# Five of sixteen score heads of the second attention layer go through ScalarE and GpSimd instead of VectorE

## The chip, the cores and the metric

One Trainium2 chip, eight cores. Each core runs the same program on two of sixteen sequences; nothing passes between cores. The metric is the device time of the slowest core, in microseconds (us). Engines are named PE (TensorE; its weight loads are PEld), DVE (VectorE), ACT (ScalarE), POOL (GpSimd) and SP (the engine that issues the DMAs). Every engine works through its own instruction list in order.

## The reference

Six stages act on x of 16 sequences x 256 tokens x 128 channels, each a layer norm, an operation and a residual add:

```python
x = x + 0.5 * _L0_ffn_ref(_layernorm(x), ...)     # 8 experts, top 2, squared relu, hidden 256
x = x + _L0_attn_ref(_layernorm(x), ...)          # 16 heads, rotary, null key, causal
x = x + 0.5 * _L0_ffn_ref(_layernorm(x), ...)
x = x + 0.5 * _L1_ffn_ref(_layernorm(x), ...)     # 8 experts, top 2, relu, hidden 512
x = x + _L1_attn_ref(_layernorm(x), ...)          # 16 heads, causal, additive table
x = x + 0.5 * _L1_ffn_ref(_layernorm(x), ...)
```

The change lies in the second attention layer. There the scores get a table that depends on the head and on the distance of query and key:

```python
att = jnp.einsum('bhtd,bhsd->bhts', q, k) / np.sqrt(D)
att = att + bias[None]                  # bias[h, t, s] = table[t - s, h]
att = jnp.where(causal[None, None], -jnp.inf, att)
att = jax.nn.softmax(att, axis=-1)
```

## The kernel before

Each core holds two sequences, called streams S0 and S1, with own SBUF tiles and four own PSUM banks each (`s.ps[:, 0..3, :]`). For each engine and stage there is a generator that yields between steps (`ffn_pe`, `attn_act`, ...). The order in which one engine takes the steps of the two streams, and of some preparation work, is written out as a string of digits in `TURNS` ("0" is the next step of S0, "1" of S1, "2" and "3" preparation work such as splitting the weights into a high and a low part); `in_turn` follows it. So each engine's list is fixed ahead of time, and a step whose semaphore isn't there holds all behind it on that engine, of either stream.

The attention of the second layer, for one stream, 16 heads h:

- PE transposes keys and queries (L528), ACT copies them to SBUF (L626).
- Maxima: PE computes scores with queries as rows into bank h % 4 (L538, L539). DVE adds the table `table_q` and takes the row maximum in one custom instruction per half (L726, two a head, with a small copy L723 ahead of each pair of heads).
- After every eight heads DVE places the negative maxima in the query staging tile (L736, L738, `place_maxima`); PE transposes that once more (L548) and ACT copies it (L630, `q2T`).
- Scores: PE computes them transposed, keys as rows, already less the maximum (L566, L567), into the bank that `BANK[h]` names: banks 1, 2, 3 in turn for h up to 13. PE waits until the bank's earlier head was read.
- DVE adds the table: `w.biased[:, h % NB, :] = s2 + table_k`, in two instructions of 256 and 128 columns (L790, L791). NB = 3 buffers, so head h also waits for the exponential of head h - 3.
- ACT takes the exponential of 384 columns from `biased` (L646) into `probs`.
- Values: after every four heads PE multiplies with V (L510, 16 matmuls, `values(j)`), a head's scores and values being issued so that `values(j)` stands behind the scores of head 4j + 7.
- ACT copies the sums (L597, `copy_sums`, ahead of head 14 and at the end), PE transposes them (L578), DVE divides (L801, L803), PE projects (L583, L588), DVE adds x (L808).

In the first attention layer (`f.null`), ACT's exponential reads PSUM, and POOL masks the probabilities (`keep`); DVE has no table to add there. POOL has no step in the second layer's attention behind the staging of the keys' low part (L487).

Names of the steps in what follows: M0 to M15 are DVE's maxima of a stream, B0 to B15 its table adds, E0 to E15 ACT's exponentials.

Of the kernel before, what the change touches and what calls it, by code (L numbers as in the profile page):

```python
# [11 lines left out]
ALU = mybir.AluOpType  # L12
# [9 lines left out]
P = 128  # L22
D = 128
T = 256
# [17 lines left out]
NULLS_AFTER = 5  # L42

VALUES_LAG = 4
HC = T + P
KQ = 3 * HD

NPR, NJ, NB = 4, 4, 3

BANK = (2, 3, 1, 2, 3, 1, 2, 3, 1, 2, 3, 1, 2, 3, 0, 2)  # L50
NEG = -1.0e30
# [19 lines left out]
class Link:  # L71
# [5 lines left out]
    def __call__(self, instruction):  # L77
# [5 lines left out]

TURNS = {
    "vector": (
        "003333003333333021103030010003033200120021011010011111101111000111000011000110000000000011011111111111111111"
        "000000100100110000000100100101011101110111011100001100010010010100010110110000100001111010111100110110010011"
        "000111000101000000110010100011101001111111111000111101011111110110011000001000010101000100110001010110011101"
        "011011011111111111"),
    "scalar": (  # L90
        "202022222020000100000003013000013111011313011113101111131000000131111111000000000000000000100011111111111011"
        "111101101001000001000000010001011110111111011111100100000000010000100010100101010100100001111011110011000101"
        "111111111111110111100000000001000100011111001101111101111100100000100000010000100001010010101010011001111111"
        "1101111111111111"),
    "gpsimd": (
        "010020102212100000211211121200002200000222112111101112100001110100000000120011000110011111111111000010000011"
        "001011111111"),
    "tensor": (
        "000000000100002000000010100000000010100110111011111101111110111111111111101000010000001001100010100001100011"
        "011000101001100110010001011011101111101110111011011011001000100000000100010000000000001010010111111110011111"  # L100
        "011111111111101101100010000000000000001000000100001000101001010011101000100011000000000110111110111101111110"
        "111111001110101111100011111001111011110001100001000111101001000000110110010101111111111100011110111001111001"
        "110010010100000100001000000000100000001100000010010010101011001101010101101110111110001111100001101111111111"
        "11111111111111111"),
}


# [252 lines left out]
def ffn_dve(nc, dve, s, g, f, link, n, c):  # L360
# [86 lines left out]
    for j in range(f.nj + 1):  # L447
# [3 lines left out]
        if j and by_vector(f, j - 1):  # L451
# [13 lines left out]

ATTN_SEMS = ("proj_psum proj_copied rotary_step qkv_ready hi_staged lo_staged slots_clear stage_ready null_prod null_score "
             "kq_psum kq_copied s1_full s1_read slot_step slots_ready max_psum q2_ready s2_full s2_biased p_raw "
             "p_ready pv_done o_copied ob_psum null_in null_exp fin_step rows_biased att_ready aT_psum aT_ready out_psum")
HALF_HEADS = H // 2


def heads(x):
# [21 lines left out]
def attn_pe(nc, pe, s, g, f, n, b):  # L494
    w, mm, tr = s.attn, nc.tensor.matmul, nc.tensor.transpose

    def values(j):

        if f.null:
            pe.wait_ge(s.p_ready, 2 * (j + 1))  # L500
        else:
            pe.wait_ge(s.p_raw, H * b + HPS * (j + 1))
        if j == SETS // 2:

            pe.wait_ge(s.p_raw if f.null else s.s2_biased, max(h for h in range(H) if BANK[h] == 1) + 1)
        for t, (lo, hi) in enumerate(((0, T), (T, HC))):
            for r in range(HPS):
                h = j * HPS + r
                o = s.ps[SLOT * r:SLOT * (r + 1), j // 2, j % 2 * T + t * P:(j % 2 + 1) * T]
                i = mm(o, w.v[:, t, h, :], w.probs[:, h // 2 % NPR, h % 2, lo:hi], start=t == 0, stop=t == 1)  # L510
        i.then_inc(s.pv_done, 1)

    yield from norm_pe(nc, pe, s, g, n)
    yield
    pe.wait_ge(s.xT_ready, n + 1)
    for t in range(ST):
        mm(s.ps[:, 1 + t, 0:3 * D], s.norm.xT[:, t * P:(t + 1) * P], f.wqkv[:, :], start=True, stop=True).then_inc(s.proj_psum, 1)  # L517
# [12 lines left out]
    for h in range(H):  # L530
        yield
        if h == 0:
            pe.wait_ge(s.kq_copied, 4 * b + 4)
        if h >= 4:
            pe.wait_ge(s.s1_read, H * b + h - 4 + 1)
        j, r = divmod(h, HPS)
        rows, o = slice(SLOT * r, SLOT * r + KQ), s.ps[:, h % 4, :]
        mm(o[:, 0:P], w.qT[rows, j, 0:P], w.kT[rows, j, 0:P], start=True, stop=True)  # L538
        mm(o[:, P:HC], w.qT[rows, j, P:T], w.kT[rows, j, 0:T], start=True, stop=True).then_inc(s.s1_full, 1)  # L539

    for half in range(2):
        yield
        pe.wait_ge(s.slots_ready, 2 * b + half + 1)
        pe.wait_ge(s.s1_read, H * b + H - 3 + half)
        for jj in range(2):
            for t in range(ST):
                at = jj * T + t * P
                i = tr(s.ps[:, half, at:at + P].bitcast(fp32r), stage_set(w.q_stage, t, 2 * half + jj), g.ident_r[:, :])  # L548
        i.then_inc(s.max_psum, 1)
    for h in range(H):  # L550
        yield
        if h == 0:
            pe.wait_ge(s.q2_ready, 2 * b + 1)
            pe.wait_ge(s.s1_read, H * b + H)
        if BANK[h] == 1 and 1 not in BANK[:h] or h == HALF_HEADS:
            pe.wait_ge(s.q2_ready, 2 * b + 2)
        if BANK[h] == 0:

            pe.wait_ge(s.o_copied, 2 * b + 1)
        earlier = [x + 1 for x in range(h) if BANK[x] == BANK[h]]  # L560
        if earlier:

            pe.wait_ge(s.p_raw if f.null else s.s2_biased, earlier[-1])
        j, r = divmod(h, HPS)
        rows, o = slice(SLOT * r, SLOT * r + KQ + 2), s.ps[:, BANK[h], :]
# [24 lines left out]


def attn_act(nc, act, s, g, f, n, b):
    w = s.attn

    def copy_sums(half):
        act.wait_ge(s.pv_done, SETS * b + SETS // 2 * (half + 1))
        nc.scalar.copy(w.oT[:, 2 * half:2 * half + 2, :], s.ps[:, half, :].rearrange("p (j t) -> p j t", t=T)).then_inc(s.o_copied, 1)  # L597

    yield from norm_act(nc, act, s, n)
    if f.null:  # L600
# [30 lines left out]
    for h in range(H):  # L631
# [5 lines left out]
        if f.null:  # L637
            act.wait_ge(s.s2_full, h + 1)
            src = s.ps[:, BANK[h], 0:HC]
        else:  # L640
            act.wait_ge(s.s2_biased, h + 1)
            src = w.biased[:, h % NB, :]
        if h % 2 == 0 and pair >= NPR:

# [2 lines left out]
        if h == 1 and f.null:  # L647
            yield
            act.wait_ge(s.null_in, 1)
            nc.scalar.activation(w.null_p[:, :], w.null_d[:, :], ACT.Exp).then_inc(s.null_exp, 1)  # L650
    yield
    copy_sums(1)
    yield
# [4 lines left out]
def attn_pool(nc, pool, s, g, f, n, b):  # L658
    w, v = s.attn, nc.gpsimd

    def keep(pair):
# [3 lines left out]
        for at in (0, T):  # L665
            d = w.probs[:, pair % NPR, :, at:at + P]
            i = v.affine_select(out=d, in_=d, pattern=[[0, 2], [1, P]], compare_op=ALU.is_ge, fill=0.0, base=0, channel_multiplier=-1)
        i.then_inc(s.p_ready, 1)

    yield from norm_pool(nc, pool, s, g, n)  # L670

# [31 lines left out]
    if f.null:  # L703
        for pair in range(PAIRS):
            yield
            keep(pair)
            if pair == NULLS_AFTER:

                yield
                pool.wait_ge(s.null_exp, 1)  # L710
                v.tensor_tensor(w.nulls[:, :, :, :],
                                f.v_null[:, :].rearrange("p (h d) -> p h d", d=HD).unsqueeze(1).broadcast_to([P, ST, H, HD]),
                                w.null_p[:, :].rearrange("p (t h) -> p t h", h=H).unsqueeze(3).broadcast_to([P, ST, H, HD]),
                                ALU.mult)


def attn_dve(nc, dve, s, g, f, n, b):
# [64 lines left out]
        v.tensor_tensor(w.null_d[:, :], w.null_s[:, :], w.top[:, :, :].rearrange("p t h -> p (t h)"), ALU.subtract).then_inc(s.null_in, 1)  # L782
    else:
        for h in range(H):
            yield
            dve.wait_ge(s.s2_full, H * b + h + 1)
            if h >= NB:
# [387 lines left out]
```

## Time and profile before

| | |
|---|---|
| runs | 313.53 us median of 3 (313.18 to 313.73) |
| profiled execution | 312.55 us; its slowest core (5) spans 310.8 us, so 1.75 us lie around the span |
| spans of the cores | 307.2 to 310.8 us, mean granted PE clock 0.835 to 0.840 |
| busy in the span of core 5 | PE 264.6, PEld 224.2, DVE 233.3, ACT 192.4, POOL 135.4 us |
| chain that ended last | PE 58%, DVE 21%, ACT 6%, issue 5%, POOL 5%, DMA 2% |

A granted clock of 1.0 is PE's 2.4 GHz, 0.5 its 1.2 GHz. Busy time is a union of the instructions' intervals, and a matmul's end is modelled. The first attention layer lies at about 55 to 107 us, the second at about 183 to 262 us, with the two streams some way apart; the rest is the expert stages.

### The profile page before, as it was taken

How to read it: one execution, taken by the hardware profiler on the slowest of the kernel's cores; microseconds unless marked ns; L12 is line 12 of the kernel's file. 1: busy time of each engine (PE TensorE's matmuls, PEld its weight loads, DVE VectorE, ACT ScalarE, POOL GpSimd, SP SyncE). 2: the span in 40 equal slices, each digit the busy share in tenths (PEclk: the TensorE clock that was granted, in tenths of full speed). 3: DMA queues.
4: the chain of work that ended last, by engine and by line, in shares of the span. 5: the costliest groups of instructions: out<-in, count | busy, mean ns of one | idle time of the engine just before them, and what ended most of it. 6: DMA issues, size and time to landing. Idle time of an engine off the chain costs nothing.

```text
span 310.8 us, 5990 instructions; the slowest of 8 cores (307.2 to 310.8 us)
## 1 busy us (share of the span) xinstructions
PE 264.6 (85%) x1992; PEld 224.2 (72%) x1992; DVE 233.3 (75%) x856; ACT 192.4 (62%) x387; POOL 135.4 (44%) x182
## 2 busy tenths in 40 slices
PE   0389699668989889699999999978779789999995
PEld 0369488437756569588899999946656468999995
DVE  2799975589952488787999687866998847888572
ACT  1579489633646548486768678406528627587762
POOL 1024058860689706042555986431000104638653
PEclk9999779855557589989999999975555859999999
DMA  6999920000000000000499990000000000000000
GB/s 93 286 232 333 209 37 2 0 2 0 3 0 2 0 2 1 0 3 0 57 120 117 123 127 5 2 2 0 2 1 0 2 0 3 0 3 0 3 18 19
DMA packets 15688, 14.07 MB, mean 45 GB/s; under 512 B 1504, under 2 KB 13608, under 8 KB 15656
## 3 DMA queue, kind: packets, MB, share of 16 engines
q1 hardware_dynamic: 15656, 13.68, 25.4%
q8 instruction: 16, 0.26, 0.4%
q14 instruction: 16, 0.13, 0.1%
HBM read 12.36 MB, written 1.31 MB: 44 GB/s over the span
## 4 chain that ended last, share of the span: by engine, by line
PE 58%; DVE 21%; ACT 6%; issue 5%; POOL 5%; DMA 2%; SPq 0%; DVEq 0%; POOLq 0%; ACTq 0%
PE s_banks L227 6%; PE s_banks L257 6%; PE s_banks L228 6%; PE s_banks L229 6%; PE s_banks L251 5%; PE s_banks L252 5%; PE s_banks L510 5%; DVE s_junk L726 4%; PE s_banks L566 3%; PE s_banks L517 2%; DMA ffn_up_raw<-in_up 2%; PE s_banks L237 2%; PE s_banks L528 2%; PE s_banks L538 2%; DVE s_scaled L379 2%
## 5 line engine op out<-in xcount | busy, mean ns | idle before, releaser
L356 POOL TENSOR_TENSOR s_h_lo<-s_h,s_h_hi 128x512 fp32r<-128x512 f32 x56 | 73.7, 1327 | 69.2 <-ACT s_h L338 66.7
L333 ACT ACTIVATE s_h_hi<-s_scaled 128x512 fp32r<-128x512 f32 x96 | 59.7, 631 | 20.1 <-DVE s_scaled L384 14.8
L227 PE MATMUL s_banks<-s_x_hi,ffn_up_hi 128*128 128x256 f32 x192 | 61.0, 318 | 3.6 <-DVE s_scaled L384 1.3
L384 DVE SCALAR_TENSOR_TENSOR s_scaled<-s_banks,b,s_wb 128x256 f32<-128x256 f32 x128 | 54.2, 476 | 12.5 <-PE s_banks L229 8.3
L228 PE MATMUL s_banks<-s_x_lo,ffn_up_hi 128*128 128x256 f32 x192 | 56.1, 292 | 0.0
L229 PE MATMUL s_banks<-s_x_hi,ffn_up_lo 128*128 128x256 f32 x192 | 55.7, 290 | 0.0
L251 PE MATMUL s_banks<-s_h_hi,ffn_down_hi 128*128 128x256 f32 x192 | 50.5, 285 | 0.0
L252 PE MATMUL s_banks<-s_h_hi,ffn_down_lo 128*128 128x256 f32 x192 | 49.7, 282 | 0.0
L338 ACT ACTIVATE s_h<-s_scaled 128x512 f32<-128x512 f32 x76 | 47.1, 621 | 0.0
L227 PEld LDWEIGHTS s_banks<-s_x_hi,ffn_up_hi 128*128 128x128 f32 x192 | 39.0, 203 | 7.5 <-DVE s_scaled L384 3.0
L257 PE MATMUL s_banks<-s_h_lo,ffn_down_hi 128*128 128x256 f32 x192 | 40.2, 292 | 1.2 <-DVE s_h_lo L394 0.9
L228 PEld LDWEIGHTS s_banks<-s_x_lo,ffn_up_hi 128*128 128x128 f32 x192 | 38.9, 203 | 0.1
L229 PEld LDWEIGHTS s_banks<-s_x_hi,ffn_up_lo 128*128 128x128 f32 x192 | 38.7, 202 | 0.0
L251 PEld LDWEIGHTS s_banks<-s_h_hi,ffn_down_hi 128*128 128x128 f32 x192 | 36.3, 189 | 0.0
L252 PEld LDWEIGHTS s_banks<-s_h_hi,ffn_down_lo 128*128 128x128 f32 x192 | 36.3, 189 | 0.0
L159 POOL TENSOR_TENSOR s_vare<-s_mv,first 128x2 f32<-128x2 f32 x12 | 2.6, 215 | 76.7 <-DVE s_mv L140 76.3
L257 PEld LDWEIGHTS s_banks<-s_h_lo,ffn_down_hi 128*128 128x128 f32 x192 | 29.4, 189 | 3.1 <-DVE s_h_lo L394 1.2
L566 PE MATMUL s_banks<-s_q2T,s_kT 26*128 26x256 f32 x64 | 21.2, 521 | 3.3 <-ACT s_oT L597 2.3
L379 DVE SCALAR_TENSOR_TENSOR s_scaled<-s_banks,s_wb 128x512 f32<-128x512 f32 x32 | 21.4, 681 | 3.2 <-PE s_banks L229 1.8
L304 ACT COPY s_wb<-s_banks 128x512 f32<-128x512 f32 x32 | 18.6, 582 | 6.8 <-PE s_banks L237 6.6
L726 DVE CUSTOM_DVE_ANT_0 s_junk<-s_banks,mask,s_null_s 128x128 bf16<-128x128 f32 x64 | 22.8, 412 | 0.0
L510 PE MATMUL s_banks<-s_probs,s_v 128*32 128x256 f32 (+1 forms) x256 | 22.3, 503 | 0.0
(159 smaller groups left out, 533.4 us busy)
## 6 DMA issues: line engine op xcount, KB each, us to landing
ffn_up_raw<-in_up SPq DMA_DIRECT2D x4, 512.0 KB, 9.1
ffn_down_raw<-in_down SPq DMA_DIRECT2D x4, 512.0 KB, 10.1
table_k<-curves_dram SPq DMA_DIRECT2D x16, 128.0 KB, 7.9
table_q<-curves_dram SPq DMA_DIRECT2D x16, 128.0 KB, 9.9
ffn_up_raw<-in_up SPq DMA_DIRECT2D x4, 256.0 KB, 7.3
ffn_down_raw<-in_down SPq DMA_DIRECT2D x4, 256.0 KB, 7.2
curves_dram<-s_curves SPq DMA_DIRECT2D x4, 256.0 KB, 9.1
wqkv<-in_wqkv SPq DMA_DIRECT2D x2, 192.0 KB, 3.3
```

The source lines that it names most:

```text
L227: mm(u, f.up_hi[:, k, :], m.x_hi[:, :], start=True, stop=False)
L228: mm(u, f.up_hi[:, k, :], m.x_lo[:, :], start=False, stop=False)
L229: last = mm(u, f.up_lo[:, k, :], m.x_hi[:, :], start=False, stop=True)
L251: mm(y, f.down_hi[:, k, :], h, start=k == 0, stop=False)
L252: mm(y, f.down_lo[:, k, :], h, start=False, stop=False)
L257: q = mm(y, f.down_hi[:, k, :], h, start=False, stop=last and i == 1 and f.b2 is None)
L333: nc.scalar.activation(m.h_hi[:, j % NH, :], m.scaled[:, j % NS, :], rounded).then_inc(s.hi_full, 1)
L338: nc.scalar.activation(m.h[:, j % NH, :], m.scaled[:, j % NS, :], rounded).then_inc(s.h_full, 1)
L356: nc.gpsimd.tensor_tensor(m.h_lo[:, j % NH, :], m.h[:, j % NH, :], m.h_hi[:, j % NH, :].bitcast(fp32), ALU.subtract).then_inc(s.lo_pool, 1)
L384: i = v.scalar_tensor_tensor(out=m.scaled[:, j % NS, k * T:(k + 1) * T], in0=s.ps[:, j % NU, k * T:(k + 1) * T], scalar=f.b1[:, 2 * j + k: ...
L510: i = mm(o, w.v[:, t, h, :], w.probs[:, h // 2 % NPR, h % 2, lo:hi], start=t == 0, stop=t == 1)
L726: i = v.tensor_tensor_reduce(out=w.junk[:, h % NJ, lo:hi], in0=s.ps[:, h % 4, lo:hi], in1=f.bias_q(h, t), scale=1.0, scalar=least, op0=ALU ...
```

## The change

For the heads in `ROUTED` the step B(h) leaves DVE. ACT copies the scores from PSUM to `biased` (`copy_scores`), and POOL adds the table in place, again in two instructions of 256 and 128 columns. ACT takes the copy of head h + 2 ahead of the exponential of head h. NB becomes 4. Two semaphores of the first layer (`p_ready`, `null_exp`) get second uses under the names `from_pool` and `for_pool`; `bank_read` and `biased_ready` say which semaphore tells that a bank was read and that a head has its table. POOL waits for the tables' DMAs once, at its first routed head.

```diff
+ROUTED = (2, 4, 7, 10, 13)
+ROUTE_LEAD = 2
-NPR, NJ, NB = 4, 4, 3
+NPR, NJ, NB = 4, 4, 4
...
+def bank_read(s, h):
+
+    return (s.for_pool, 1 + routed(h)) if h in ROUTED else (s.s2_biased, h + 1 - routed(h))
...
-            pe.wait_ge(s.p_raw if f.null else s.s2_biased, earlier[-1])
+            pe.wait_ge(*(s.p_raw, earlier[-1]) if f.null else bank_read(s, earlier[-1] - 1))
...
+    def copy_scores(h):
+        act.wait_ge(s.s2_full, H * b + h + 1)
+        if h >= NB:
+            act.wait_ge(s.p_raw, H * b + h - NB + 1)
+        nc.scalar.copy(w.biased[:, h % NB, :], s.ps[:, BANK[h], 0:HC]).then_inc(s.for_pool, 1)
...
-            act.wait_ge(s.s2_biased, h + 1)
+            if h + ROUTE_LEAD in ROUTED:
+                copy_scores(h + ROUTE_LEAD)
+                yield
+            act.wait_ge(*biased_ready(s, h))
...
+    else:
+        for h in ROUTED:
+            yield
+            if h == ROUTED[0]:
+                pool.wait_ge(g.load_tables, 16 * 4 * P // COPIES)
+            pool.wait_ge(s.for_pool, 1 + routed(h))
+            at = w.biased[:, h % NB, :]
+            v.tensor_tensor(at[:, 0:T], at[:, 0:T], f.bias_k(h, T), ALU.add)
+            v.tensor_tensor(at[:, T:HC], at[:, T:HC], f.bias_k(h, P), ALU.add).then_inc(s.from_pool, 1)
...
         for h in range(H):
+            if h in ROUTED:
+                continue
```

All four strings of `TURNS` are new, from their first digits on, so the order of steps differs in every stage. Read digit by digit, the stretches that matter here are (S0's steps bare, S1's with a prime, C a copy by ACT, G an add by POOL, P `place_maxima`):

```
DVE before: B0 B1 M0' M1' B2 B3 M2' B4 M3' B5 B6 B7 M4' M5' M6' B8 M7' B9 B10 P' M8'..M15' P' B11 B12 B13 B0' B1' B2' B3' B14 B4' B15 B5'..B11' ...
DVE after:  B0 B1 M0' B3 M1' M2' B5 M3' M4' M5' B6 M6' M7' B8 P' M8' B9 M9'..M15' P' B11 B12 B0' B1' B3' B14 B15 B5' B6' B8' B9' ...
ACT after:  C2 E0 E1 C4 E2 E3 E4 C7 E5 E6 E7 C10 E8 q2T' E9 E10 C13 E11 q2T' E12 E13 copy_sums C2' E0' E1' E14 C4' E15 E2' E3' E4' C7' E5' copy_sums E6' E7' C10' E8' ...
POOL after: G2 G4 G7 G10 G13 G2' G4' G7' G10' G13', then the norm of S0's next stage
```

In the first attention layer POOL's list before is: high-low split of a weight block (L978), S1's expert step (L356), S0's clearing of its staging tiles (L677 to L682), the rotary products (L692, L693), L697, L487. After, S0's clearing and rotary products stand ahead of S1's expert step, and that weight block behind L487. On DVE S1's maxima M0', M1' come between S0's M9 to M13 there instead of behind M15. In the first of the expert stages of the second layer (about 130 to 205 us), S1's first steps on all engines come later against S0's, by about three of S0's sixteen steps.

## Rows read from the trace of the kernel before

**Rows 1.** Stretch, length; busy us of PE, PEld, DVE, ACT, POOL; PE's clock; DMA:

```profile
60.00:82.00 22.00, 17.50 (x96) 13.36 (x96) 19.12 (x112) 9.98 (x23) 9.52 (x18) 0.50 0.01 1
...
217.00:232.60 15.60, 12.84 (x90) 9.45 (x88) 15.56 (x96) 5.50 (x11) 0.00 (x0) 0.50 0.01 2
232.60:249.00 16.40, 13.78 (x134) 9.05 (x134) 13.99 (x53) 12.66 (x28) 0.90 (x2) 0.71 0.00 1
...
262.00:311.00 49.00, 45.40 (x382) 44.08 (x380) 34.62 (x90) 31.95 (x60) 28.05 (x23) 1.00 0.02 7
```

**Rows 2.** Chain that ended last, 215 to 245 us: start, length, what:

```profile
217.00 0.41 DVE s_biased_scores L790
...
226.02 0.57 PE s_banks L566
...
226.71 1.44 PE s_banks L510 x16
```

**Rows 3.** Waits in 217 to 232.6 us: total, times, longest:

```profile
ACT s_probs L646 <- DVE s_biased_scores L791: 4.8, 5, 1.8
...
PE s_banks L538 <- DVE s_top L726: 1.1, 1, 1.1
...
PE s_banks L566 <- DVE s_biased_scores L791: 0.8, 2, 0.5
```

**Rows 4.** DVE's timeline: start, length, instruction:

```profile
228.99 0.15 DVE L723 COPY s_dve_carrier<-first 128x1 f32<-128x1 f32 x1
...
230.16 0.15 DVE L723 COPY s_dve_carrier<-first 128x1 f32<-128x1 f32 x1
...
232.95 0.42 DVE L790 TENSOR_TENSOR s_biased_scores<-s_banks,table_k 128x256 f32<-128x256 f32 x1
...
233.48 0.41 DVE L790 TENSOR_TENSOR s_biased_scores<-s_banks,table_k 128x256 f32<-128x256 f32 x1
```

**Rows 5.** ACT's groups over the span, by shape: busy us, mean ns:

```profile
L304 ACT COPY s_wb<-s_banks 128x512 f32<-128x512 f32 x32 | 18.6, 582 | 6.8 <-PE s_banks L237 6.6
...
L175 ACT COPY s_xT<-s_banks 128x256 f32<-128x256 f32 x12 | 4.5, 374 | 6.5 <-PE s_banks L168 6.5
```

**Rows 6.** ACT's timeline, exponentials one behind the other:

```profile
238.14 2.31 ACT L646 ACTIVATE s_probs<-s_biased_scores 128x384 f32<-128x384 f32 x5 [0.53 <-DVE s_biased_scores L791]
```

**Rows 7.** POOL's groups over the span, by shape:

```profile
L356 POOL TENSOR_TENSOR s_h_lo<-s_h,s_h_hi 128x512 fp32r<-128x512 f32 x56 | 73.7, 1327 | 69.2 <-ACT s_h L338 66.7 <-PE s_banks L257 2.2
...
L159 POOL TENSOR_TENSOR s_vare<-s_mv,first 128x2 f32<-128x2 f32 x12 | 2.6, 215 | 76.7 <-DVE s_mv L140 76.3
L686 POOL TENSOR_TENSOR s_x<-s_x,bo 128x256 f32<-128x256 f32 x2 | 1.5, 734 | 0.0
```

**Rows 8.** POOL's timeline, 48 to 58 us:

```profile
48.49 1.75 POOL L978 TENSOR_TENSOR ffn_down_lo<-ffn_down_raw,ffn_down_hi 128x512 fp32r<-128x512 f32 x1
51.30 1.29 POOL L356 TENSOR_TENSOR s_h_lo<-s_h,s_h_hi 128x512 fp32r<-128x512 f32 x1 [1.06 <-ACT s_h L338]
...
56.36 0.97 POOL L487 TENSOR_TENSOR s_k_stage<-s_qkv,s_k_stage 128x256 fp32r<-128x256 f32 x1
```

**Rows 9.** PE's timeline at 57.3 us; in brackets the idle time before it:

```profile
57.48 0.34 PE L528 MATMUL s_banks<-ident_r,s_k_stage 128*128 128x128 f32 x2 [1.93 <-POOL s_k_stage L487]
```

**Rows 10.** Timeline of DVE and POOL where they work side by side:

```profile
44.30 1.29 POOL L978 TENSOR_TENSOR ffn_up_lo<-ffn_up_raw,ffn_up_hi 128x512 fp32r<-128x512 f32 x1
...
44.54 1.61 DVE L394 TENSOR_TENSOR s_h_lo<-s_h,s_h_hi 128x512 fp32r<-128x512 f32 x1 [0.22 <-ACT s_h L338]
...
66.95 1.27 POOL L976 TENSOR_TENSOR ffn_down_lo<-ffn_down_raw,ffn_down_hi 128x512 fp32r<-128x512 f32 x1
...
67.52 0.15 DVE L723 COPY s_dve_carrier<-first 128x1 f32<-128x1 f32 x1
```

**Rows 11.** DVE lines over the span: min/median/max ns, first and last start:

```profile
L384 DVE SCALAR_TENSOR_TENSOR s_scaled<-s_banks,b,s_wb x128: 467/474/486, 147.7 to 303.9; 128x256 f32<-128x256 f32 x128
...
L394 DVE TENSOR_TENSOR s_h_lo<-s_h,s_h_hi x20: 676/690/1606, 20.5 to 146.1; 128x512 fp32r<-128x512 f32 x20
```

More of the change, by code:

```diff
@@ L85 @@
     "vector": (
[L86 to L89, printed above, removed]
+        "003303033333333011033302100230002000130002100101111110111110101110000110011000000100010000101111111111111111"
@@ L90 @@
+        "000000100100011000100010001001011100111011100101010101000101000010001000011011110001110101111100100101011010"
+        "100011100101000000101101110110110111111110011100111101100110000100000011010010010100100111010010011101111111"
+        "11011111"),
     "scalar": (
-        "202022222020000100000003013000013111011313011113101111131000000131111111000000000000000000100011111111111011"
-        "111101101001000001000000010001011110111111011111100100000000010000100010100101010100100001111011110011000101"
@@ L93 @@
-        "111111111111110111100000000001000100011111001101111101111100100000100000010000100001010010101010011001111111"
-        "1101111111111111"),
+        "202022202020012001000300003030001101313101110111131111100130000131111111000000000000000000001101111111111101"
+        "111101101001000000100000100001011110111011110101010110010000100000000100000001010001110111101111001100011011"
+        "111111111111110111100000000000000100001000111010111110111111110111110100010000000001000010001100101000011110"
@@ L95 @@
+        "11010110111101111111111111"),
     "gpsimd": (
-        "010020102212100000211211121200002200000222112111101112100001110100000000120011000110011111111111000010000011"
-        "001011111111"),
+        "010020012210001002111211122000200200002221121112110110100011120001020000000110010001111111111111000001111100"
+        "0010000001110011111111"),
     "tensor": (
-        "000000000100002000000010100000000010100110111011111101111110111111111111101000010000001001100010100001100011"
-        "011000101001100110010001011011101111101110111011011011001000100000000100010000000000001010010111111110011111"
@@ L101 @@
[L101 to L104, printed above, removed]
+        "000000000010012001000000000000000010010011101111101011111111111111111111101000100000100101100010010100101000"
@@ new lines @@
+        "100100011001100010110001011101101111110110111011011011001001000000000001000100000001000100010111111110011011"
+        "111111101101001100110110100100000000001000000001000100000000000000001010011001100101011111111101101111111011"
+        "111111000110011011111011010111111011110000110001000111001010001010101110100110011111111100011101100111111001"
+        "110100110010000000000010000000010010100000000010100011010001010010111110011101111000101001101111111111111111"
+        "11011111111111111"),
@@ L467, with routed, biased_ready @@
              "kq_psum kq_copied s1_full s1_read slot_step slots_ready max_psum q2_ready s2_full s2_biased p_raw "
-             "p_ready pv_done o_copied ob_psum null_in null_exp fin_step rows_biased att_ready aT_psum aT_ready out_psum")
+             "from_pool pv_done o_copied ob_psum null_in for_pool fin_step rows_biased att_ready aT_psum aT_ready out_psum")
 HALF_HEADS = H // 2
+def routed(h):
+    return sum(x <= h for x in ROUTED)
+def bank_read(s, h):
+    return (s.for_pool, 1 + routed(h)) if h in ROUTED else (s.s2_biased, h + 1 - routed(h))
+def biased_ready(s, h):
+    return (s.from_pool, PAIRS + routed(h)) if h in ROUTED else (s.s2_biased, h + 1 - routed(h))
 def heads(x):
@@ L499, in values @@
         if f.null:
-            pe.wait_ge(s.p_ready, 2 * (j + 1))
+            pe.wait_ge(s.from_pool, 2 * (j + 1))
         else:
@@ L503, in values @@
         if j == SETS // 2:
-            pe.wait_ge(s.p_raw if f.null else s.s2_biased, max(h for h in range(H) if BANK[h] == 1) + 1)
+            last = max(h for h in range(H) if BANK[h] == 1)
+            pe.wait_ge(*(s.p_raw, last + 1) if f.null else bank_read(s, last))
         for t, (lo, hi) in enumerate(((0, T), (T, HC))):
@@ L649, in attn_act @@
             act.wait_ge(s.null_in, 1)
-            nc.scalar.activation(w.null_p[:, :], w.null_d[:, :], ACT.Exp).then_inc(s.null_exp, 1)
+            nc.scalar.activation(w.null_p[:, :], w.null_d[:, :], ACT.Exp).then_inc(s.for_pool, 1)
     yield
@@ L667, in keep @@
             i = v.affine_select(out=d, in_=d, pattern=[[0, 2], [1, P]], compare_op=ALU.is_ge, fill=0.0, base=0, channel_multiplier=-1)
-        i.then_inc(s.p_ready, 1)
+        i.then_inc(s.from_pool, 1)
     yield from norm_pool(nc, pool, s, g, n)
@@ L709, in attn_pool @@
                 yield
-                pool.wait_ge(s.null_exp, 1)
+                pool.wait_ge(s.for_pool, 1)
                 v.tensor_tensor(w.nulls[:, :, :, :],
```

## The prediction

> **What bounds the kernel now.** I read the page's busy slices first, then the busy times by stretch for the stage that is changed, then the chain and the waits of that stage, and last the timelines that give prices.
>
> Over the span PE is busiest, but PE's share doesn't say what sets the end of this stage. From 217.0 to 232.6 us, where S0's table adds and S1's maxima share DVE, DVE is busy 15.56 of 15.6 us, PE 12.84 at a granted clock of 0.50 (1.2 GHz), ACT 5.50 and POOL 0.00 [rows 1]. The chain agrees for the first nine microseconds: from 217.00 it stays on DVE until a score matmul of S0 at 226.02, and then goes over to PE, which spends 1.44 us at 1.2 GHz on one set of values [rows 2]. PE's waits there are 1.1 us for a maximum and 0.8 us for a table add; ACT's exponentials wait 4.8 us for table adds [rows 3]. So in this first half DVE is the limit, with PE some 2 us behind it.
>
> In the second half, 232.6 to 249.0 us, S1's table adds, S0's last heads and all values run together: DVE 13.99 of 16.4 us, PE 13.78 at a mean clock of 0.71, ACT 12.66 [rows 1]. No engine is full; each step waits for the one before it, and ACT has 3.7 us to spare.
>
> The first attention layer has the same shape in 60 to 82 us: DVE 19.12 of 22 us, PE at 0.50 [rows 1]. Its DVE work isn't touched by the change, but its start is, by the new order.
>
> **The change part by part.** *Off DVE.* Back to back, a table add costs DVE 0.53 us (232.95 to 233.48, both instructions), a head's maxima 0.585 us (228.99 to 230.16 is two heads) [rows 4]. Ten heads a core are 5.3 us.
>
> *Onto ACT.* The trace has no copy of 128 x 384 from PSUM; 256 columns take 374 ns and 512 take 582 ns [rows 5], so 384 take about 0.48 us, and certainly between the two. Exponentials of that width come every 0.46 us (2.31 us for five) [rows 6], so a copy takes one such place: 10 x 0.48 = 4.8 us.
>
> *Onto POOL.* A sum of two SBUF tiles takes 1327 ns at 512 columns, 734 at 256, 215 at 2 [rows 7]. 128 columns lie between 215 and 734; on the line through the two wide ones it is 0.44 us, which I take as the nearest. A routed head costs POOL 1.17 us (0.95 to 1.47), 11.7 us in all, in a stretch where POOL has 0.90 us of work [rows 1]: free, unless ACT waits for it. The only POOL work behind the adds is the norm of S0's next stage, and G13' is asked for while S0 is still dividing; I cost it at nothing.
>
> *The hand-over.* PE starts 0.15 us after POOL's step that it waited for (56.36 + 0.97 to 57.48) [rows 8, 9]. With two of these, copy to exponential takes 0.48 + 0.15 + 1.17 + 0.15 = 1.95 us; two exponentials between take 0.93. So with ACT back to back each routed head leaves a gap of about 0.5 us; with other steps between, none. NB = 4 gives one more buffer and costs nothing by itself.
>
> *The port.* POOL's adds now run beside DVE's work. Where a DVE instruction with both inputs in SBUF meets a POOL sum it is held: 1.61 us for L394 beside a sum that began 0.24 us earlier [rows 10], against a median of 690 ns [rows 11]. One with a PSUM input and one SBUF input isn't: all 128 of L384 took 467 to 486 ns through stages in which POOL sums run half the time [rows 11]. Table adds and maxima are of the second kind, so I cost them at nothing; `place_maxima` (L738) is of the first, twice in S1's maxima, 0 to 0.9 us each (1.61 less 0.69); it is short, and POOL works about a third of the time there, so I take 0.1 in all.
>
> What speaks against more is DVE's small copy L723, SBUF to SBUF, which stands ahead of each pair of maxima. One that began at 67.52, inside a POOL sum of 66.95 to 68.22, took 0.15 us [rows 10], as in the stretch without POOL [rows 4]: not held, price 0; the other case is a rival below. The Trainium skill, "SBUF — State Buffer", section "Who interferes with whom", says that copies can enter a mode in which they take the ports shared with GpSimd, and that whoever comes second then waits for the whole instruction. By that rule S1's eight copies could each wait for an add; the row shows the contrary.
>
> *First half, summed.* Between 217.0 and 232.6 DVE does eleven table adds and sixteen maxima (11 x 0.53 + 16 x 0.585 = 15.2, with two P it is the whole stretch). Afterwards the same stretch, to the second P', holds seven adds (B0, 1, 3, 5, 6, 8, 9): 4 x 0.53 = 2.1 us less, the most it can gain. The least is 0, if PE at 1.2 GHz is full without its 1.9 us of waits. Nearest is the part in which the chain is on DVE, 217 to 226: it holds G2, G4 and G7, 1.6 us; less what the hand-overs and P cost, I take 1.3 us. ACT's gaps are covered here: it is busy 5.50 of 15.6 us.
>
> *Second half, summed.* DVE loses six adds (13 of S0, five of S1), 3.2 us. ACT gains six copies, 2.9 us: 12.66 + 2.9 = 15.5 of 16.4 us. So the most it can gain is 0.9 us, then ACT is full; the most it can lose is the six gaps too, 15.5 + 6 x 0.5 = 18.5, 2.1 us. I take 0: what DVE gives, ACT takes.
>
> *The new order.* In the first attention layer PE waits 1.93 us for S0's keys [rows 9], because POOL does a weight block (1.75) and S1's expert step (1.29 us, after a wait of 1.06) ahead of S0's steps [rows 8]. Put ahead, these are ready while S1's experts still end, and that wait can go: at most 1.93 us. S1's expert step then comes behind S0's clearing and rotary products, for part of which it would wait anyway, and ACT now stages S0's keys ahead of S1's last copy. With S1's maxima put among S0's, part is given back later. I take 0.8 us (0 to 1.9). In the expert stages PE is the limit whatever the order (45.40 of 49 us at the end, at 2.4 GHz [rows 1]); the steps are the same, so I take 0, with 1 us either way.
>
> **Sum.** 1.3 + 0 + 0.8 - 0.1 = 2.0 us off the profiled execution of 312.55 us (span 310.8 and 1.75 around it): 310.5. That execution lies 1.0 us under the median of the runs, 313.53; the same step there gives 311.5 us.
>
> **The rivals.** *ACT's queue (slower).* From the second q2T' on, ACT's list holds copies among exponentials, and a copy of head h + 2 also waits for the scores of h + 2 on PE, while E(h) behind it is ready. If each of the six costs 0.48 + x, the second half grows once 6(0.48 + x) passes the 3.7 us to spare, x = 0.14; it takes back the forecast's 2.0 us at x = 0.5. With the gap of 0.5 and 0.3 of waiting for a score, x = 0.8: 6 x 1.28 = 7.7, less 3.7 to spare and less 2.0, is 2.0 us over 313.5: 315.5. For it: ACT's 12.66 us. Against: ACT's new list has other steps between copy and exponential at C2', C4', C7' and C13'.
>
> *PE takes it back (no change).* PE at 1.2 GHz is full without DVE's waits, the first half gains nothing, and the order's 0.8 us is lost in the expert stages: 313.5. For it: 12.84 of 15.6 us, and the chain's change to PE at 226. Against: heads follow each other with waits inside PE's busy time.
>
> *DVE was the whole of it (faster still).* 2.1 in the first half, 0.9 in the second, 1.9 in the first layer: 4.9, 308.6 us.
>
> *The port holds the copies (slower).* S1's eight L723, half of them beside an add of 0.73 us [rows 7]: 2.9 us against the forecast's 2.0, so 314.4 us. Against it is the row at 67.52 [rows 10].
>
> **How the numbers follow.** About 0.2% (0.6 us) is what these runs can tell from no change. Forecast 0.52 (its own range 309.9 to 312.8), ACT's queue 0.17, PE 0.13, DVE whole 0.15, port 0.03. Faster: 0.52 + 0.15 = 0.67; same 0.13; slower 0.20. The range leaves out half of the two outer cases, 0.16: 308.6 to 315.2 us. Predicted: 311.5 us.
>
> **What would show it.** DVE at about 13 of 15 us in the first half, with the second P' some 1.3 us earlier after B0; ten copies near 0.48 us; POOL pairs near 1.17 us; ACT above 15 us in the second half with no more than 0.5 us of waits for each routed exponential; DVE's L723 at 0.15 us; PE's 1.93 us wait at S0's first L528 gone. Wrong it would be if ACT's copies wait for PE for more than that, if PE's share of the first half rises to full while its length stays, or if the expert stages grow by more than 1 us.

## The result, and the profile after

The changed kernel takes 311.19 us (median of 5 runs, 310.86 to 312.17) against 313.18 (312.39 to 313.73) on the same chip: ratio 0.9947, 95% interval 0.9922 to 0.9973. The prediction was 311.5 us. The total is right, but it is a sum of parts that the prediction put elsewhere: the new order of the expert stages gains about 2 us, the new order behind S0's last norm loses between 0.7 and 2.8 us, and the prediction had both at nothing. That the two nearly cancel is luck. Some executions are slow, with the cores of a die at a lower clock; the times here and below are medians of the others.

Spans and clocks of the cores, changed kernel:

```profile
core 1: 303.9 us, clock 0.854
...
core 4: 309.5 us, clock 0.840
...
die 0 (median of its cores): 304.6 us, clock 0.854
die 1 (median of its cores): 307.6 us, clock 0.845
```

Before, the eight spans lay between 307.2 and 310.8 us; now they lie between 303.9 and 309.5. In these two profiled executions the median core gained 3.8 us (309.65 to 305.8) and the slowest, which is the metric, 1.3. Over the five executions of the changed kernel and 46 of the kernel before, it is 3.6 us (310.05 to 306.45) and about 2 (311.55 to 309.5). The cores run the same program; most of their difference goes with the granted clock, which is 0.860 to 0.849 on the six shorter cores and 0.840 on the two longest.

Stretches of the changed kernel, core 4, as [rows 1]: the first half (from S0's first table add B0 to S1's second `place_maxima`, P'), from there to S0's x (the end of DVE's add of the attention's result to x), to S1's x, and to the end:

```profile
214.78:228.29 13.51, 12.21 (x92) 9.09 (x89) 13.44 (x89) 6.61 (x15) 4.56 (x8) 0.50 0.01 2
228.29:243.96 15.67, 12.74 (x114) 8.67 (x114) 8.92 (x31) 13.27 (x32) 6.86 (x12) 0.69 0.01 1
243.96:262.00 18.04, 16.29 (x106) 13.00 (x107) 11.43 (x40) 8.89 (x19) 3.79 (x5) 0.62 0.00 1
262.00:309.40 47.40, 44.20 (x369) 42.74 (x367) 34.51 (x88) 29.82 (x57) 27.40 (x22) 1.00 0.03 7
```

The first half, 15.64 us before, is 13.51 now, and DVE is as full as it was (13.44 us). From P' to S0's x the kernel before had (core 5):

```profile
232.63:246.64 14.01, 11.84 (x114) 8.14 (x114) 11.89 (x43) 11.60 (x26) 0.00 (x0) 0.73 0.00 1
```

Now DVE has 8.92 us of work there in 15.67, and ACT 13.27. At the end PE is still the limit, 44.20 of 47.40 us.

The operations whose prices were bounded: duration in ns (min/median/max), first and last start:

```profile
L623 ACT COPY s_biased_scores<-s_banks x10: 459/474/489, 215.5 to 241.6; 128x384 f32<-128x384 f32 x10
L751 POOL TENSOR_TENSOR s_biased_scores<-s_biased_scores,table_k x10: 722/728/731, 216.2 to 242.1; 128x256 f32<-128x256 f32 x10
L752 POOL TENSOR_TENSOR s_biased_scores<-s_biased_scores,table_k x10: 449/456/463, 216.8 to 242.8; 128x128 f32<-128x128 f32 x10
```

DVE's small copy (L723 before, [rows 10]) over the whole span, and one of them inside a POOL add on the timeline:

```profile
L761 DVE COPY s_dve_carrier<-first x32: 139/149/155, 60.0 to 227.0; 128x1 f32<-128x1 f32 x32
```
```profile
217.31 0.73 POOL L751 TENSOR_TENSOR s_biased_scores<-s_biased_scores,table_k 128x256 f32<-128x256 f32 x1
...
217.55 0.15 DVE L761 COPY s_dve_carrier<-first 128x1 f32<-128x1 f32 x1
```

Waits of the first half, as [rows 3]:

```profile
ACT s_biased_scores L623 <- PE s_banks L587: 1.6, 2, 0.8
ACT s_probs L675 <- DVE s_biased_scores L831: 1.3, 1, 1.3
...
PE s_banks L586 <- DVE s_biased_scores L831: 0.4, 1, 0.4
```

ACT's waits for DVE's table adds fell from 4.8 to 1.3 us, but its copies wait 1.6 us for PE's scores; PE's wait of 1.1 us for a maximum is gone. The chain between 221 and 241 us, as [rows 2]:

```profile
221.09 0.48 PE s_banks L586
...
223.47 1.44 PE s_banks L530 x16
...
232.31 1.44 PE s_banks L530 x16
...
234.63 2.72 PE s_banks L530 x32
...
239.45 0.47 ACT s_biased_scores L623
239.92 0.07 issue
239.99 0.72 POOL s_biased_scores L751
240.71 0.43 POOL s_biased_scores L752
```

The chain goes over to PE 6.3 us after B0 (214.78), where it was 9.0, and at 239.45 to the new path, ACT's copy and POOL's adds. ACT's timeline there, and the PE instruction that waits behind it:

```profile
239.43 0.48 ACT L623 COPY s_biased_scores<-s_banks 128x384 f32<-128x384 f32 x1 [1.62 <-PE s_banks L587]
...
241.16 0.52 ACT L675 ACTIVATE s_probs<-s_biased_scores 128x384 f32<-128x384 f32 x1 [0.42 <-POOL s_biased_scores L752]
...
242.37 0.36 ACT L684 COPY s_xT<-s_banks 128x256 f32<-128x256 f32 x1
```
```profile
242.79 0.71 PE L608 MATMUL s_banks<-wo,s_xT 128*128 128x128 f32 x4 [1.56 <-ACT s_xT L684]
```

S1's copy of head 10 waits 1.62 us for its scores, an exponential 0.42 for POOL, and S0's result, which PE waits 1.56 us for, stands behind both.

At the start of the first attention layer PE's 1.93 us for S0's keys [rows 9] are gone; it goes from the last expert matmuls straight into the transposes:

```profile
56.47 0.44 PE L296 MATMUL s_banks<-first,s_yT 128*128 128x128 f32 x2 [0.88 <-ACT s_yT L347]
56.66 0.89 PE L548 MATMUL s_banks<-ident_r,s_k_stage 128*128 128x128 f32 x8
```

### The profile page after: what moved, and what is told of

The parts are those of the page before. It is cut to its first block, busy times and chain, and to the rows that moved or that the text cites. A ratio compares the mean times of both kernels' runs of the same rounds, so it can differ in the third digit from the quotient of the medians.

```text
span 309.5 us, 6000 instructions; the slowest of 8 cores (303.9 to 309.5 us)
## 1 busy us (share of the span) xinstructions
PE 267.3 (86%) x1992; PEld 227.1 (73%) x1992; DVE 230.0 (74%) x836; ACT 194.2 (63%) x397; POOL 147.0 (47%) x202
## 4 chain that ended last, share of the span: by engine, by line
PE 63%; DVE 17%; ACT 9%; issue 5%; POOL 2%; DMA 2%; SPq 0%; DVEq 0%; ACTq 0%; POOLq 0%
PE s_banks L231 6%; PE s_banks L261 6%; PE s_banks L530 6%; PE s_banks L233 6%; PE s_banks L232 6%; PE s_banks L255 6%; PE s_banks L256 5%; DVE s_junk L764 4%; PE s_banks L586 4%; PE s_banks L241 3%; PE s_banks L598 2%; DMA ffn_up_raw<-in_up 2%; PE s_banks L548 2%; DVE s_scaled L383 2%; PE s_banks L558 2%
## 5 line engine op out<-in xcount | busy, mean ns | idle before, releaser
L360 POOL TENSOR_TENSOR s_h_lo<-s_h,s_h_hi 128x512 fp32r<-128x512 f32 x56 | 74.8, 1345 | 71.1 <-ACT s_h L342 69.5
L388 DVE SCALAR_TENSOR_TENSOR s_scaled<-s_banks,b,s_wb 128x256 f32<-128x256 f32 x128 | 54.9, 478 | 13.5 <-PE s_banks L233 11.1
L233 PE MATMUL s_banks<-s_x_hi,ffn_up_lo 128*128 128x256 f32 x192 | 56.4, 294 | 0.0
L255 PE MATMUL s_banks<-s_h_hi,ffn_down_hi 128*128 128x256 f32 x192 | 52.1, 293 | 0.1
L256 PE MATMUL s_banks<-s_h_hi,ffn_down_lo 128*128 128x256 f32 x192 | 50.4, 285 | 0.0
L530 PE MATMUL s_banks<-s_probs,s_v 128*32 128x256 f32 (+1 forms) x256 | 23.0, 516 | 0.0
```

What stands on the lines that cost most here:

```text
L233: last = mm(u, f.up_lo[:, k, :], m.x_hi[:, :], start=False, stop=True)
L255: mm(y, f.down_hi[:, k, :], h, start=k == 0, stop=False)
L256: mm(y, f.down_lo[:, k, :], h, start=False, stop=False)
L360: nc.gpsimd.tensor_tensor(m.h_lo[:, j % NH, :], m.h[:, j % NH, :], m.h_hi[:, j % NH, :].bitcast(fp32), ALU.subtract).then_inc(s.lo_pool, 1)
L388: i = v.scalar_tensor_tensor(out=m.scaled[:, j % NS, k * T:(k + 1) * T], in0=s.ps[:, j % NU, k * T:(k + 1) * T], scalar=f.b1[:, 2 * j + k: ...
```

## The experiments

For the order, A is a string of `TURNS` of the changed kernel and B of the kernel before; A[:232] are its first 232 digits. The ratio is to the kernel before on the same chip (313.17, 313.42 or 313.43 us). The stage lengths in us are worked out from DVE's instructions in the trace of one execution, and are medians over the eight cores. The first three are S1's second, third and fourth stage, each from S1's x of the stage before to its own; "to B0" begins at the end of S1's fourth stage, and the last column is the sum from there on.

| kernel | first attention layer | second expert stage | third expert stage | to B0 | B0 to P' | P' to S0's x | to S1's x | to the end | sum |
|---|---|---|---|---|---|---|---|---|---|
| before | 58.97 | 35.04 | 54.04 | 11.57 | 15.64 | 14.11 | 16.41 | 47.72 | 105.45 |
| changed | 58.06 | 34.39 | 53.41 | 10.82 | 13.51 | 15.48 | 17.38 | 47.50 | 104.69 |
| order only | 57.15 | 34.38 | 53.42 | 10.75 | 15.64 | 14.83 | 16.22 | 47.70 | 105.14 |
| routing only | 58.99 | 35.16 | 54.05 | 11.58 | 13.51 | 15.88 | 18.04 | 47.50 | 106.51 |
| old tail | 58.20 | 35.09 | 53.41 | 10.74 | 13.51 | 15.57 | 16.42 | 47.71 | 103.95 |
| routing, old order | 58.97 | 35.02 | 54.04 | 11.57 | 13.51 | 15.81 | 15.88 | 47.71 | 104.48 |
| expert order | 58.76 | 34.36 | 53.41 | 11.03 | 15.64 | 14.80 | 16.21 | 47.70 | 105.38 |
| first half only | 57.60 | 34.38 | 53.40 | 10.77 | 13.51 | 14.51 | 16.00 | 47.70 | 102.49 |
| four heads, old order | 59.09 | 35.12 | 54.05 | 11.58 | 13.51 | 14.72 | 16.21 | 47.71 | 103.73 |

**Order only** (the kernel before with)

```diff
-"vector": B, "scalar": B, "gpsimd": B, "tensor": B
+"vector": A[:232]+B[232:], "scalar": A[:235]+B[235:], "gpsimd": A[:95]+B[95:], "tensor": A[:373]+B[373:]
```

> The kernel before with the new order of steps up to S0's first table add of the second layer, and the old order from there on; all sixteen heads stay on DVE, three buffers. Theory A (most of the gain is the order ahead of the second layer's scores: between the end of S1's first stage and the end of its fourth, the median core went from 148 to 146 us): about 1.6 us less than before, 311.6 us, and S1's first attention stage near 58.1 us against 59.0. Theory B (the prediction's own split, 0.8 us for the order, 1.3 for the routing): 312.4 us. If the order is worth nothing, 313.2.

309.66 us, ratio 0.9898 (0.9879 to 0.9917). With no head routed it is faster than the changed kernel. Theory A holds, and more: the order ahead of B0 is worth over 3 us, so what is left of the change costs.

**Routing only** (the changed kernel with)

```diff
-"vector": A, "scalar": A, "gpsimd": A, "tensor": A
+"vector": B[:232]+A[232:], "scalar": B[:235]+A[235:], "gpsimd": B[:95]+A[95:], "tensor": B[:373]+A[373:]
```

> The changed kernel with the old order of steps up to S0's first table add of the second layer: routing, four buffers and the new order from there on alone. Theory A: the second attention stage of S1 becomes 0.4 us shorter and the end 0.2, so 312.6 us. Theory B: 1.3 us less, 311.9 us. If the routing's second half gives back all that the first gains: 313.2 us. In all three the first half, from S0's first table add to S1's second place_maxima, should be some 2 us shorter than before.

314.28 us, ratio 1.0042 (1.0023 to 1.0061): slower than before. The first half is shorter by 2.13 us, as in all three theories; then 1.8 us are lost up to S0's x and 1.6 from there to S1's x. None of the three had it above before.

**First layer's order** (the kernel before with)

```diff
+"vector": A[:118]+B[118:], "scalar": A[:120]+B[120:], "gpsimd": A[:53]+B[53:], "tensor": A[:177]+B[177:]
```

> The kernel before with the new order only up to the end of the first attention layer. Theory A1 (the gain of the order is PE's wait at S0's first key transpose, and what follows from it in the first attention layer): the first attention stage of S1 at 58.1 us and the expert stage behind it at 34.4 without a stretch at 1.2 GHz around 130 us; 1.4 us less than before, 311.8 us. Theory A2 (the gain is in the expert stages of the second layer, 54.0 to 53.4 us and 47.7 to 47.5): the first attention stage is shorter, but the whole is no more than 0.6 us faster, 312.6 us or above.

312.95 us, ratio 0.9988 (0.9972 to 1.0005). The first attention layer is 0.9 us shorter on the median core, as A1 has it, but the next stage isn't (35.18 us), and the slowest core shows little: the layer's length, 58.9 to 59.4 us on the cores before, is 57.3 to 60.1 here. A2 is nearer.

**Short adds on DVE** (the kernel before with)

```diff
+SHORT = (3, 4, 7, 10, 13)
...
-            v.tensor_tensor(out[:, 0:T], s2[:, 0:T], f.bias_k(h, T), ALU.add)
+            a, c = (2, 2) if h in SHORT else (T, P)
+            v.tensor_tensor(out[:, 0:a], s2[:, 0:a], f.bias_k(h, a), ALU.add)
```

and the second half likewise.

> The kernel before with its own order; heads 3, 4, 7, 10 and 13 of both streams get the table on two columns of each half only (the rest of their buffer holds older scores), so DVE's ten adds cost about 0.25 us in place of 0.53 and ACT and POOL get nothing. It leaves out most of five heads' table and scores. What relief of DVE by itself is worth: 4 x 0.28 = 1.1 us in the first half. Theory C (DVE bounds the first half and the end follows it): S1's second place_maxima 1.1 us earlier after S0's first add and the kernel 1.0 us faster, 312.2 us. Theory D (the second half gives it back by itself, without any copy on ACT, because PE's scores and values at 1.2 GHz set it): the first half is 1.1 us shorter and the kernel within 0.3 us of before, 313.0 us.

311.98 us, ratio 0.9965 (0.9949 to 0.9981). The first half is 14.62 us, 1.02 shorter, and the kernel 1.1 us faster. Theory C: DVE bounds the first half, and what it gives there reaches the end when nothing is put on ACT. Six of the ten short adds lie behind the first half; from P' to the end the stages are only 0.2 us shorter (78.06 against 78.24).

**Old tail** (the changed kernel with)

```diff
+"vector": A[:276]+B[286:], "scalar": A[:285]+B[275:], "gpsimd": A[:107]+B[97:], "tensor": A[:435]+B[435:]
```

> The changed kernel with the old order of steps behind S0's norm of the last stage; routing and all else as changed. In the routing-only run S0's expert weights were transposed 9.3 us after S0's x in place of 8.3, with a set of S1's values ahead of the gate matmuls and S1's sums ahead of the weights. Theory F (a part of what the routing stretch loses is this order, not the routing): 0.5 to 1.0 us under the changed kernel, about 310.4 us, with the stretch from S0's x to the end at 64.0 in place of 64.9 us. Theory G (the loss is ACT's copies alone): 311.2 us, within 0.3.

309.27 us, ratio 0.9865 (0.9831 to 0.9899), 0.82% or 2.6 us under the changed kernel: theory F, and more than expected. By the stages the tail itself gives 0.7 us on the median core (104.69 against 103.95) and 1.4 on core 4, the changed kernel's slowest, which needs 105.3 us from the end of S1's fourth stage on; the rest of the 2.6 is no stage of the tail, and the two intervals allow for a difference of 0.7 us. PE's timeline behind S0's last norm, changed kernel:

```profile
247.33 1.51 PE L530 MATMUL s_banks<-s_probs,s_v 128*32 128x256 f32 x16
248.77 1.02 PE L270 MATMUL s_banks<-gate,s_xT 128*128 128x8 f32 x4
...
251.07 1.91 PE L598 MATMUL s_banks<-first,s_oT 128*128 128x128 f32 x8
252.77 0.42 PE L278 MATMUL s_banks<-ident_bf,s_wparts 128*72 128x128 bf16 x2
```

and with the old tail (core 7):

```profile
247.23 1.02 PE L270 MATMUL s_banks<-gate,s_xT 128*128 128x8 f32 x4 [0.46 <-ACT s_xT L179]
248.18 1.51 PE L530 MATMUL s_banks<-s_probs,s_v 128*32 128x256 f32 x16
...
251.12 0.43 PE L278 MATMUL s_banks<-ident_bf,s_wparts 128*72 128x128 bf16 x2
```

S0's x is ready at 243.96 and 243.32 us. In the new order S1's values stand ahead of S0's gate (L270) and S1's sums (L598) ahead of its expert weights (L278), which come 8.8 us after x instead of 7.8. The granted clock goes the same way: from S0's x to S1's x it is 0.62 in the changed kernel and 0.69 here. The run exchanges the whole order behind S0's norm on all four engines, so that these steps are what costs is read from the timeline, not shown by itself.

**First half only** (the changed kernel with)

```diff
-ROUTED = (2, 4, 7, 10, 13)
+ROUTED = (2, 4, 7, 10)
...
+def routes(s):
+
+    return () if s.number else ROUTED
```

`routes(s)` in place of `ROUTED`, and before's order from S1's second `place_maxima` on.

> The changed kernel with only S0's heads 2, 4, 7 and 10 routed, and the order of before from S1's second place_maxima on: four routed heads in the first half, none in the second. Theory H (the six copies of the second half are what loses): S0's first add to S1's second place_maxima 13.5 us as in the changed kernel, from there to S0's x 14.1 as before; so about 2 us under the order alone, 307.8 us. Theory I (PE with what is left of scores and values takes the first half's gain back, with no copy in its way): from place_maxima to S0's x 15.5 us or more, and 309.7 us as with the order alone.

308.71 us, ratio 0.9851 (0.9831 to 0.9872). Stretches with the old tail (ten heads), then with four, P' to S0's x and S0's x to S1's x:

```profile
227.73:243.32 15.59, 12.66 (x114) 8.63 (x114) 8.92 (x31) 13.27 (x32) 6.84 (x12) 0.70 0.00 1
243.32:259.75 16.43, 14.52 (x102) 11.19 (x103) 10.30 (x39) 8.20 (x17) 3.33 (x4) 0.69 0.00 1
```
```profile
227.87:242.39 14.52, 12.57 (x114) 8.39 (x114) 11.75 (x43) 11.67 (x26) 0.00 (x0) 0.67 0.00 1
242.39:258.42 16.03, 13.06 (x102) 10.30 (x103) 10.21 (x39) 8.00 (x17) 3.32 (x4) 0.79 0.01 1
```

The ten-head kernel needs 1.07 us more to S0's x, with ACT at 13.27 us in place of 11.67, and another 0.4 to S1's x, where the same 102 matmul records take PE 14.52 us at a clock of 0.69 in place of 13.06 at 0.79. So with the new order ahead of B0, routing six more heads in the second half costs about 1.5 us. The 0.4 of it behind S0's x is not the copies' alone: with the same ten heads and the old order ahead ("routing, old order" below) PE has the faster clock there too:

```profile
246.27:262.11 15.84, 13.36 (x102) 10.04 (x103) 10.32 (x39) 8.25 (x17) 3.33 (x4) 0.78 0.00 1
```

Theory H holds for the stages; the kernel's time is 0.9 us above the one expected.

**POOL's adds short** (the changed kernel with)

```diff
-            v.tensor_tensor(at[:, 0:T], at[:, 0:T], f.bias_k(h, T), ALU.add)
+            v.tensor_tensor(at[:, 0:2], at[:, 0:2], f.bias_k(h, 2), ALU.add)
```

and the second half likewise.

> The changed kernel with POOL's table adds cut to two columns of each half (it leaves out nearly all of the table for the routed heads): a pair near 0.4 us in place of 1.17, ACT's copies unchanged. Theory J (the hand-over over POOL is what the second half loses): ACT's 0.6 us of waits for POOL there go, and those of the steps behind them; 310.4 us. Theory K (it is ACT's copies, their length and their waits for PE's scores): within 0.3 us of the changed kernel, 311.2 us.

310.69 us, ratio 0.9913 (0.9894 to 0.9932): 0.5 us under the changed kernel by the medians, 1.1 by the ratios, whose intervals overlap. POOL's pair is 0.39 us in place of 1.18. S0's x comes 0.5 us earlier behind P' (14.98 against 15.48), S1's x follows it 0.7 us later (18.04 against 17.38), and the sum of the stages is 104.86 us, no shorter. The time lies between the two theories, the stages speak for K: by them POOL's time is no part of what reaches the end; by the times a small part of the loss stays possible.

**S0's finish ahead** (the old tail with these moves)

```diff
 DVE:  ...
+divide S0
 B S1
-divide S0
 ACT:  ...
+copy aT S0
 E10' C13' E11'
-copy aT S0
 PE:   ...
+transpose att S0
 scores S1, scores S1
-transpose att S0
```

> As the run with the old tail, and S0's last steps put ahead of S1's heads: on DVE the division ahead of one table add, on PE the transposes of the result ahead of two scores, on ACT the copy of the transposed result ahead of E10', C13' and E11'. In the routing-only run that copy starts 1.2 us after its data, behind S1's copy and a wait for POOL. S0's x should come 1.2 us earlier after S1's second place_maxima. Theory L (S0's x sets when the last stage begins, and so the end): 1.0 us under the run with the old tail. Theory M (the end is set by all that PE has left, S1's heads included, and by its clock): the same as the run with the old tail within 0.3 us.

310.01 us, ratio 0.9875 (0.9846 to 0.9904): the intervals don't tell it from the old tail. S0's x comes 13.94 us after P', 1.6 us earlier, and S1's x just as much later after it (18.02 against 16.42); the sum is 103.94 against 103.95. Theory M: S0's finish behind ACT's queue, which looks worst on the timeline, does not set the end.

**Routing, old order on both sides** (the changed kernel with)

```diff
+"vector": B[:232]+A[232:276]+B[286:], "scalar": B[:235]+A[235:285]+B[275:],
+"gpsimd": B[:95]+A[95:107]+B[97:], "tensor": B[:373]+A[373:435]+B[435:]
```

> All ten heads routed as changed, with the old order both ahead of S0's first table add and behind S0's norm of the last stage; only the steps between are in the new order. If the parts found so far add up (first half 2.1 us shorter, the six copies of the second half 1.5 us, the new tail 1.0 us): 0.4 us under before, 312.8 us. The prediction's terms for the routing alone: 1.3 us under, 311.9 us. If the routing itself loses, whatever stands around it: 313.9 us or more.

311.77 us, ratio 0.9952 (0.9938 to 0.9966), 1.5 us under before. Routing ten heads gains by itself. The first theory has the sign right and is 1.0 us short of it, the prediction's own terms are nearest. Against "routing only" the new tail alone makes 0.9%, 2.8 us, and 2.0 by the stages.

**Expert stages' order** (the kernel before with)

```diff
+"vector": B[:118]+A[118:232]+B[232:], "scalar": B[:120]+A[120:235]+B[235:],
+"gpsimd": B[:53]+A[53:95]+B[95:], "tensor": B[:177]+A[177:373]+B[373:]
```

> The kernel before with the new order only from the end of the first attention layer to S0's first table add of the second: the expert stages between. Theory A2 (these stages gain by themselves): S1's expert stage 53.4 in place of 54.0 us and from its end to S0's first add 10.75 in place of 11.57, 0.9 to 1.4 us under before, 312.0 us. Rival (the gain is there only behind the new first attention layer): 313.2 us.

311.53 us, ratio 0.9932 (0.9907 to 0.9956), 2.1 us, and 1.4 by the two expert stages and the sum: theory A2. With the 0.4 of the first layer's order this is 2.5 of the 3.2 us that both orders gain together; the intervals allow for the rest. Where the first of it comes from, two stretches of the kernel before (core 5) around 130 us:

```profile
124.00:130.90 6.90, 4.51 (x39) 4.10 (x37) 5.78 (x20) 2.87 (x8) 0.90 (x1) 1.00 0.00 0
130.90:134.30 3.40, 3.17 (x17) 2.79 (x16) 2.28 (x7) 2.52 (x5) 0.47 (x2) 0.51 0.02 5
```

the same of this run (core 4), and PE's longest wait there, before and in this run:

```profile
124.80:131.70 6.90, 5.08 (x40) 4.27 (x39) 5.04 (x18) 3.18 (x7) 0.85 (x1) 1.00 0.00 0
131.70:135.10 3.40, 2.80 (x22) 2.36 (x22) 2.48 (x8) 2.43 (x6) 0.88 (x2) 1.00 0.02 5
```
```profile
PE s_banks L274 <- DVE s_wparts L442: 2.4, 1, 2.4
...
PE s_banks L274 <- DVE s_wparts L442: 1.3, 1, 1.3
```

Before, that wait for S1's expert weights was 2.4 us; PE was busy 4.51 of 6.9 us, and then the granted clock fell to 1.2 GHz. Here it stays at 2.4, and the stage is 0.7 us shorter. The changed kernel's cores differ in just this: its slowest two keep a stretch of 3.4 us at 1.2 GHz there and need 35.1 us, the others 34.4. So with that stretch the new order gains nothing in this stage, and most of its gain there is that most cores are without it. Without it the old order needs 34.8 us (two cores of "first layer's order"). One core doesn't fit: core 5 of this run has the stretch and needs 34.4. What decides is not PE's wait alone, which is 1.3 us on the changed kernel's core 4, with the stretch, and on its core 0, without. Where the third expert stage's 0.6 us come from was not traced.

**Five heads in the first half** (as "first half only", with)

```diff
-ROUTED = (2, 4, 7, 10)
+ROUTED = (2, 4, 6, 8, 10)
```

> As the run with four heads of S0 routed in the first half, with five: 2, 4, 6, 8 and 10. DVE loses one more add, 0.53 us. Theory C2 (DVE still bounds the first half): 12.98 us from S0's first add to S1's second place_maxima in place of 13.51, and 0.5 us under that run, 308.2 us. Rival (PE, busy 12.2 of 13.5 us there at 1.2 GHz, or ACT's longer list takes over): 13.3 us or more, and 308.7 us or above.

308.22 us, ratio 0.9836 (0.9812 to 0.9859). The time is the one expected by C2, the reason isn't: the first half is 13.65 us, no shorter, as its rival had it, and DVE no longer fills it:

```profile
214.51:228.15 13.64, 12.04 (x91) 8.67 (x89) 13.08 (x87) 7.04 (x16) 5.69 (x10) 0.50 0.01 2
```

At four routed heads DVE is still full (13.44 of 13.51 us), at five it isn't (13.08 of 13.64); what bounds the first half then was not tried. The intervals don't tell this run from the one with four.

**Four heads, old order** ("first half only", whose strings are F, with)

```diff
+"vector": B[:232]+F[232:], "scalar": B[:235]+F[235:], "gpsimd": B[:95]+F[95:], "tensor": B[:373]+F[373:]
```

> As the run with four heads of S0 routed in the first half, with the old order ahead of S0's first table add: routing of the first half alone, against the kernel before. Theory H: the first half 2.1 us shorter, from S1's second place_maxima to the end 78.2 us as before, so 2.0 us under before, 311.2 us. Theory I (what follows takes it back): 312.9 us or above.

311.24 us, ratio 0.993 (0.9913 to 0.9948), the time of theory H, though from P' to the end 0.4 us are given back (78.64 against 78.24). Four heads routed gain 2.2 us, ten 1.5, with intervals that overlap (1.7 and 1.0 by the sums of the stages). So with the old order ahead the six heads more cost 0.7 us, half of what they cost with the new.

The version with four or five heads of S0 routed and the new order up to P', 308.2 to 308.7 us, beats both kernels.

## Why the prediction came out, point by point

*First half, -1.3 us taken, -2.1 the most.* Measured -2.13 in every kernel with these heads routed: the upper bound. DVE set it to its end; PE, 12.2 of 13.5 us busy, was not in the way, and the allowance for it was too large. The short adds show it from the other side.

*Second half, 0 taken (-0.9 to +2.1).* The size was off: +1.2 us from P' to the end with the old order on both sides (79.40 against 78.24 by the table), and 0.7 to 1.5 between ten heads and four. The mechanism named, what DVE gives ACT takes, fits the stretch up to S0's x (ACT 11.60 us before, 13.27 now; DVE 11.89 and 8.92), where both comparisons of ten heads with four have 1.1 us. "ACT above 15 us" failed: 13.27 of 15.67. The sum was made over 232.6 to 249.0, past S0's x. Of the rival "ACT's queue" the waits are there (a copy 1.62 us for its scores, an exponential 0.42 for POOL, S0's finish behind them), but its price is not that of those waits: without POOL's time, or with S0's finish moved ahead, the end stays. What was shown is that the six heads routed there cost it, together with the order of steps that goes with them; no run took the copies' time alone away, and how much of it reaches the end, by PE's time at 1.2 GHz behind S0's x, is left open.

*The routing as a whole, -1.3.* -1.5 us with the old order around it; with the new order up to B0, 309.27 against 309.66, whose intervals overlap.

*The new order in the first attention layer, -0.8 (0 to -1.9).* PE's wait is gone, and the layer is 0.9 us shorter on the median core; by itself it gives the kernel 0.4 us, which its interval (0.9972 to 1.0005) doesn't tell from none.

*The expert stages, "the steps are the same, so I take 0, with 1 us either way".* This step failed, twice. The order from the end of the first attention layer to B0 gains 2.1 us, and behind S0's last norm it loses 2.6 to 2.8 by the times, 0.7 to 2.0 by the stages. The argument was that PE is the limit there at 2.4 GHz; it overlooked that at the seams PE does wait (2.4 us for S1's weights before), and that PE's order there changes when S0's experts start (expert weights 8.8 us after x in place of 7.8). The two errors have opposite signs, and so have the other two: the first half gained 0.8 us more than was taken, the second half lost 1.2 where nothing was taken. That the total held is luck.

*Prices.* Copies 0.474 us (0.48), POOL's pair 1.18 us (1.17), the hand-over from ACT to POOL 0.07 (0.15). The 0.1 us for `place_maxima` was not spent: on this core its L738 (now L776) met no POOL add in S1's maxima and took 0.19 us, as before. DVE's small copy is 139 to 155 ns in all 32, so the rival of the held port is out; it had half of S1's eight copies beside an add, on this core one was, and it took 0.15 us. The Trainium skill, "SBUF — State Buffer", "Who interferes with whom", says that a copy can enter a mode in which it takes the ports shared with GpSimd, and that whoever comes second is then blocked; in this copy of one column no such wait shows.

*Rivals.* "PE takes it back" is out in the first half (13.51 us with PE at 1.2 GHz); "DVE was the whole of it" was right there and wrong behind it.

## What to carry to other kernels

A new order of steps is a change of its own: cut it at points where both orders have done the same steps, and time each piece. Moving work off the bounding engine pays only in the stretch that it bounds; here four heads gave all that ten did. On eight cores look at all of them: the median core gained 3.6 us and the slowest about 2.

## What was not expected of the hardware

Cores with the same program come out up to 5.6 us apart (303.9 and 309.5), and their granted clock goes with it (0.854 and 0.840). The first attention layer is 56.9 us long on one core of the changed kernel and 58.6 on another, though all eight have the same instructions in the same order; in the kernel before all eight lay within 0.5 us. In the stage behind it a stretch of 3.4 us at 1.2 GHz is there on two cores and not on six. What makes a core fall on one side or the other was not tried.
